# Edge scores of a graph attention layer: A2 in one product of 512 columns per unit, with the heads in a shared PSUM bank

## The diff under test

Before, a batch of four units is 16 products of 128 columns: chunk c of unit m goes to PSUM rows 32c to 32c+31, with a copy of A2 shifted to eight columns of its own for each m. The result, 128x128, lies in the bank that also holds the spread ids of the next unit (`ps_lo`). Now a batch is four products of 512 columns: unit m, all four chunks at once, goes to rows 32m to 32m+31. The result is 128x512 and takes a whole bank, that of the second half of the turned edges (`ps_e[:, 1]`). So TensorE waits for ScalarE's copy of that half before it makes the heads, and turns the next second half only when ScalarE has read the heads; that turn moves behind the ranks. ScalarE reads the heads ahead of the unit's `low`. `raised` and `kept` are one buffer of 128x512 (the buffer `share`, of the index work, lies in it too), the head sum is four products of four columns each, and the scores are put in order as they are copied. VectorE's compare for the next unit no longer waits for `raised`. The scoring of the third part is as it was.

```diff
--- before.py
+++ after.py
@@ -768,9 +768,30 @@
         def batch_heads(pe, o, i, k):
 
             pe.wait_ge(o.mid_ready, i * o.units + k + 1)
-            for n in range(k // BATCH * BATCH, k + 1):
-                last = heads(pe, o, i, n)
+            first = k // BATCH * BATCH
+            if past_unit(o, i, first - 1):
+                pe.wait_ge(o.raised_ready, batch_at(o, i, k))
+            for n in range(first, k + 1):
+                m = n - first
+                last = pe.matmul(o.ps_s[m * COLS:(m + 1) * COLS, :], a2_at[:, 0, :],
+                                 o.mid[:, n % o.mid.shape[1], :, :].rearrange("p c e -> p (c e)"), start=True, stop=True,
+                                 skip_group_check=True)
             return last
+
+        def batch_sums(pe, o, i, k):
+
+            at = k // BATCH * BATCH * UNIT
+            pe.wait_ge(o.kept_ready, batch_at(o, i, k) + 1)
+            for c in range(UNIT):
+                last = pe.matmul(o.ps_sum[:, P + at + c * BATCH:P + at + (c + 1) * BATCH], o.kept[:, c * P:(c + 1) * P],
+                                 same_edge[:, 0:BATCH], start=False, stop=True, skip_group_check=True)
+            return last
+
+        def take_batch(dve, o, i, k):
+
+            n, at = batch_size(o, i, k), k // BATCH * BATCH * UNIT
+            return nc.vector.tensor_copy(score[:, bass.ds(i * (o.units * UNIT) + (o.first * UNIT + at), n * UNIT)].rearrange("p (m c) -> p m c", c=UNIT),
+                                         o.ps_sum[:, P + at:P + at + BATCH * UNIT].rearrange("p (c m) -> p m c", m=BATCH)[:, 0:n, :])
 
         def sum_heads(pe, o, i, k):
 
@@ -788,14 +809,17 @@
             first = k // BATCH * BATCH
             act.wait_ge(o.s_ready, heads_count(o, i, k))
             if past_unit(o, i, first - 1):
-                act.wait_ge(o.kept_ready, batch_at(o, i, k))
-            nc.scalar.activation(o.raised[:], o.ps_s[:, 0:P], ACT.Identity, bias=b2_at[:, 0:1]).then_inc(o.raised_ready, 1)
+                if o.inside:
+                    act.wait_ge(o.sum_made, sum_count(o, i, first - 1))
+                else:
+                    act.wait_ge(o.kept_ready, batch_at(o, i, k))
+            nc.scalar.activation(o.raised[:], o.ps_s[:, 0:o.raised.shape[1]], ACT.Identity, bias=b2_at[:, 0:1]).then_inc(o.raised_ready, 1)
 
         def keep_heads(dve, o, i, k):
 
             first = k // BATCH * BATCH
             dve.wait_ge(o.raised_ready, batch_at(o, i, k) + 1)
-            if past_unit(o, i, first - 1):
+            if not o.inside and past_unit(o, i, first - 1):
                 dve.wait_ge(o.sum_made, sum_count(o, i, first - 1))
             nc.vector.scalar_tensor_tensor(o.kept[:], o.raised[:], SLOPE, o.raised[:], ALU.mult, ALU.max).then_inc(o.kept_ready, 1)
 
@@ -805,7 +829,9 @@
             at = bass.ds(i * (o.units * UNIT) + o.first * UNIT, w)
             dve.wait_ge(o.sum_made, sum_count(o, i, units_left(o, i) - 1))
             if o.inside:
-                nc.vector.tensor_copy(score[:, at], o.ps_sum[:, P:P + w]).then_inc(o.scored, 1)
+                for k in range(0, units_left(o, i), BATCH):
+                    op = take_batch(dve, o, i, k)
+                op.then_inc(o.scored, 1)
             else:
                 dve.wait_ge(mask_chain, 2)
                 nc.vector.tensor_tensor(score[:, at], o.ps_sum[:, P:P + w], weight[:, at], ALU.add).then_inc(o.scored, 1)
@@ -831,8 +857,6 @@
 
             n = o.onehot.shape[1]
             dve.wait_ge(o.lo_spread, spread_count(o, i, k))
-            if o.inside and past_unit(o, i, k - 2) and ended(o, i, k - 2):
-                dve.wait_ge(o.raised_ready, batch_at(o, *ended(o, i, k - 2)) + 1)
             if past_unit(o, i, k - n):
                 dve.wait_ge(o.z_ready, z_count(o, i, k - n))
             nc.vector.tensor_scalar(o.onehot[:, k % n, :, :], o.ps_lo[:, k % o.ps_lo.shape[1], :, :], part[:, 0:1], None, ALU.is_equal
@@ -866,7 +890,8 @@
             lo_all = tmp("lo_all", [P, NG, PER], U8)
             rel_all = tmp("rel_all", [P, NG, PER], U8)
             bkt_all = tmp("bkt_all", [P, NG, PER], U8)
-            share = tmp("share", [P, SEG, PER])
+            raised0 = tmp("raised0", [P, UNIT * P])
+            share = raised0[:].rearrange("p (g j) -> p g j", j=PER)
             edges = tmp("edges", [P, UNROLL, PER, P])
             mixed = tmp("mixed", [P, 2, PER, P])
             hot = tmp("hot", [P, 2, PER, NBK], BF16)
@@ -886,15 +911,15 @@
             ps_early = ps_rank[:, 2 * P:3 * P]
             ps_dve = psum("ps_dve", [P, 512])
             ps_ls = psum("ps_ls", [P, 512])
-            ps_s0 = ps_ls[:, 2 * P:]
+            ps_s0 = ps_e[:, 1, :, :].rearrange("p k e -> p (k e)")
             unit_made = sem("unit_made")
             o = Scores(inside=True, units=BODY, first=0, u_total=INSIDE,
                        u_rows=tmp("u_rows0", [P, RING, UNIT, U0]), q_bits=tmp("q_bits0", [P, RING, BITS * D], BF16),
                        lo_b=tmp("lo_b0", [P, 4, UNIT], BF16), onehot=tmp("onehot0", [P, 2, UNIT, P], BF16),
                        low=tmp("low0", [P, 1, UNIT, P]), mid=tmp("mid0", [P, BATCH, UNIT, P]),
-                       raised=tmp("raised0", [P, P]), kept=tmp("kept0", [P, P]),
+                       raised=raised0, kept=raised0,
                        ps_lo=ps_ls[:, 0:2 * P].bitcast(BF16).rearrange("p (a c e) -> p a c e", a=1, c=UNIT),
-                       ps_z=psum("ps_z0", [P, 1, UNIT, P]), ps_s=ps_s0, ps_sum=ps_s0,
+                       ps_z=psum("ps_z0", [P, 1, UNIT, P]), ps_s=ps_s0, ps_sum=ps_ls[:, 2 * P:],
                        u_in=[sem(f"u_in0_{r}") for r in range(RING)],
                        lo_ready=sem("lo_ready0"), lo_spread=unit_made, one_ready=sem("one_ready0"), z_ready=unit_made,
                        low_ready=sem("low_ready0"), mid_ready=sem("mid_ready0"), s_ready=unit_made,
@@ -1237,13 +1262,15 @@
 
                 @block.tensor
                 def _(pe):
-                    def turn_half(s, u, b):
+                    def turn_half(s, u, b, batch=None):
 
                         if b == 0:
                             pe.wait_ge(edges_in[u], count(s, u, 16))
                             pe.wait_ge(onehot_ready, s + 1)
                         if at_least(s, 1):
                             pe.wait_ge(feats_ready, s * 2 + (b - 1))
+                        if batch is not None:
+                            pe.wait_ge(o.raised_ready, batch_at(o, *batch) + 1)
                         for k in range(HALF):
                             last = pe.transpose(ps_e[:, b, k, :], edges[:, u, b * HALF + k, :], ident[:])
                         return last
@@ -1286,13 +1313,14 @@
                         make_rows(s, u, 2)
                         make_rows(s, u, 3)
 
-                    def unit(i, k):
+                    def unit(s, i, k):
                         if ended(o, i, k - 1):
+                            pe.wait_ge(feats_ready, s * 2 + 2)
                             batch_heads(pe, o, *ended(o, i, k - 1))
                         if has_unit(o, i, k + 1):
                             spread_lo(pe, o, *unit_of(o, i, k + 1))
                         if ended(o, i, k - 2):
-                            sum_heads(pe, o, *ended(o, i, k - 2))
+                            batch_sums(pe, o, *ended(o, i, k - 2))
                         make_z(pe, o, i, k).then_inc(unit_made, 1)
 
                     def sum_early(s, b, q):
@@ -1313,16 +1341,17 @@
                         make_rows(s, u, 0)
                         make_rows(s, u, 1)
                         for n in units[:late]:
-                            unit(*n)
+                            unit(s, *n)
                         if more:
-                            turn_half(s + 1, v, 1)
                             if closes(early):
                                 sum_early(s + 1, early[1], early[2])
                             rank(s + 1, v)
+                            i, k = units[0]
+                            turn_half(s + 1, v, 1, ended(o, i, k - 1))
                         make_rows(s, u, 2)
                         make_rows(s, u, 3)
                         for n in units[late:]:
-                            unit(*n)
+                            unit(s, *n)
 
                     flag = pe.value_load(local_i[0:1, 0:1], min_val=0, max_val=1)
                     with pe.If(flag):
@@ -1336,8 +1365,9 @@
                         pe.wait_ge(row_done, START * HALF)
                         spread_lo(pe, o, 0, 0).then_inc(unit_made, 1)
                         both_steps(pe, both)
+                        pe.wait_ge(feats_ready, 2 * NG)
                         batch_heads(pe, o, LAST_BODY, END).then_inc(unit_made, 1)
-                        sum_heads(pe, o, LAST_BODY, END).then_inc(unit_made, 1)
+                        batch_sums(pe, o, LAST_BODY, END).then_inc(unit_made, 1)
 
                 @block.scalar
                 def _(act):
@@ -1384,9 +1414,9 @@
```

(2 more changed lines are left out.)

## The program it belongs to

```python
h = relu(layernorm(x))                       # x: 12500 x 128
q, k, v, n = h@Wq+bq, h@Wk+bk, h@Wv+bv, h@Wn+bn
eh = edge_attr @ We + be                     # 412500 edges x 64 features
z = leaky_relu(concat(q[src], k[dst], eh) @ A1 + b1, 0.2)   # per edge, 128 values
s = leaky_relu(z @ A2 + b2, 0.2)             # per edge, 8 heads
w = softmax(mean over heads of s, over all edges)
y = n + segment_sum(w * v[dst], src)
out = x + gamma * layernorm(y) + beta
```

## Where the time went without the edit

| what | value |
|---|---|
| time, median of 3 runs (lowest to highest) | 5411.15 us (5410.25 to 5413.9) |
| profiled execution: time / span | 5411.93 us / 5410.2 us |
| busy share PE, PEld, DVE, ACT, POOL | 84%, 67%, 77%, 51%, 59% |
| 400 to 1000 us: busy PE / DVE / ACT / POOL, POOL instructions | 382.99 / 347.23 / 222.41 / 456.46 us, 472 |
| 1000 to 1600 us: the same | 503.76 / 441.04 / 261.89 / 455.67 us, 474 |
| 2800 to 3400 us: the same | 541.94 / 479.72 / 327.32 / 455.89 us, 474 |
| granted TensorE clock, 2800 to 3400 us | 0.99 of full speed |

### Its profile

One profiled execution on the slowest core, in us unless ns is written; L12 is line 12 of the kernel. 1 busy time (PEld: TensorE's weight loads), 2 busy tenths in 40 slices (PEclk: granted clock), 3 DMA queues, 4 the chain that ended last, 5 costly groups with the idle time before them and its releaser, 6 DMA issues. The chain is left out here.

```text
span 5410.2 us, 143976 instructions
## 1 busy us (share of the span) xinstructions
PE 4529.0 (84%) x35480; PEld 3644.0 (67%) x35865; DVE 4144.6 (77%) x11136; ACT 2741.6 (51%) x6463; POOL 3200.4 (59%) x3406
## 2 busy tenths in 40 slices
PE   8656566888888887899989989989889699889888
PEld 3544455666666665677777777777777477788888
DVE  7655555777777776778877877878877588899998
ACT  5333333444444444555555555555555233677777
POOL 3677777777777777777777777777777200000000
PEclk9888888999999999999999999999999899999999
DMA  6788867888888876777877877877877588999998
GB/s 209 186 251 255 253 189 220 267 263 262 266 262 263 251 212 198 227 238 239 245 237 238 245 237 236 246 237 237 245 238 232 162 219 220 259 261 258 263 266 232
DMA packets 1964809, 1288.07 MB, mean 238 GB/s; under 512 B 638970, under 2 KB 1857185, under 8 KB 1964700
## 3 DMA queue, kind: packets, MB, share of 16 engines
q1 hardware_dynamic: 1780245, 838.11, 59.8%
q0 software_dynamic: 154752, 435.99, 21.6%
q10 hardware_dynamic: 29704, 12.84, 0.9%
HBM read 716.22 MB, written 570.23 MB: 238 GB/s over the span
## 5 line engine op out<-in xcount | busy, mean ns | idle before, releaser
L1218 POOL DMA_INDIRECT slots<-rows,slot_i x3224 | 3108.7, 964 | 995.2 <-issue 907.7
L1277 PE MATMUL ps_row<-win,mixed 128*128 128x256 f32 x5840 | 1539.2, 410 | 288.4 <-ACT rows L1357 280.6
L1277 PEld LDWEIGHTS ps_row<-win,mixed 128*128 128x128 f32 x5840 | 1110.3, 203 | 491.4 <-ACT rows L1357 344.1
L1357 ACT ACTIVATE rows<-ps_row 128x512 f32<-128x512 f32 x1460 | 884.9, 606 | 107.6 <-PE ps_row L1277 107.2
L1354 ACT ACTIVATE rows<-lo_all 128x8 f32 (+1 forms) x403 | 87.2, 216 | 1539.8 <-DMA slots<-rows,slot_i 1539.8
L819 ACT ACTIVATE low<-ps_z 128x512 f32<-128x512 f32 x882 | 534.9, 606 | 536.3 <-PE ps_z L751 310.8
L1248 PE MATMUL ps_e<-ident,edges 128*128 128x128 f32 x3224 | 514.6, 285 | 287.7 <-ACT mixed L1346 206.2
L1248 PEld LDWEIGHTS ps_e<-ident,edges 128*128 128x128 f32 x3224 | 417.8, 147 | 456.9 <-ACT mixed L1346 210.9
L847 DVE TENSOR_TENSOR mid<-low,ps_z 128x512 f32<-128x512 f32 x882 | 601.6, 682 | 142.1 <-ACT low L819 114.6
L751 PE MATMUL ps_z<-onehot,q_bits 128*128 128x512 bf16 x2261 | 635.8, 381 | 21.8 <-DVE onehot L838 1.7
L838 DVE TENSOR_SCALAR onehot<-ps_ls,part 128x512 bf16<-128x512 bf16 x654 | 314.7, 481 | 352.6 <-ACT raised L792 184.9
(11 more groups left out here) (209 smaller groups left out, 6457.5 us busy)
## 6 DMA issues: line engine op xcount, KB each, us to landing
u_rows<-slots SPq DMA_DIRECT2D x1176, 258.0 KB, 3.4
edges<-edge_attr_dram SPq DMA_DIRECT2D x403, 256.0 KB
v_own<-slots SPq DMA_DIRECT2D x392, 258.0 KB, 3.8
q_bits<-qb_tab SPq DMA_DIRECT2D x882, 96.0 KB, 3.2
slots<-no_row SPq DMA_DIRECT2D x98, 528.0 KB
slots<-rows,slot_i POOLq DMA_INDIRECT x3224
early_v<-slots SPq DMA_DIRECT2D x196, 258.0 KB
slots<-no_row SPq DMA_DIRECT2D x98, 396.0 KB
```

The lines of the kernel that those rows point to most:

```text
L1218: pool.indirect_dma_start(slots_tab[h], bass.IndirectOffsetOnAxis(slot_i[:, u, j:j + 1], 0), rows[:, u, j, :], None).then_inc(scattered[u] ...
L1277: last = pe.matmul(bank[:, j % 2, :], mixed[:, u % 2, j, :], win[:, u, :], start=True, stop=True)
L1357: nc.scalar.activation(rows[:, u, 2 * k:2 * k + 2, 0:2 * U0].rearrange("p j (a c) -> p j a c", a=2)[:, :, :, 0:D], row_bank(s, k).rearrang ...
```

## Timing with the edit

Run time stayed within half a per cent, up by 0.41%.

The changed kernel took 5432.67 us (median of 8 runs, 5428.97 to 5440.8) against 5410.7 us for the kernel before in the same comparison (median of 8, 5409.11 to 5415.49). The ratio is 1.0041, 95% interval 1.0030 to 1.0052: slower by about 22 us, 16 to 28 us by the interval. The profiled execution took 5429.88 us (before 5411.93 us), its span is 5428.1 us (before 5410.2 us), so the two traces show 17.9 us of it.

A forecast was written before the change was run, and what follows sets the result against it. GpSimd's scatter, one indirect DMA every 1.26 us, was taken to bound the groups; 1 to 2 us of effects per 20.2 us stay hidden, as does the tail, and the third part is unchanged: sum 0 us, 5411 us, range 5405 to 5418.

The forecast's parts named there:

- GpSimd's scatter sets the pace: Between groups 76 and 403: one indirect DMA every 1.26 us, 0.96 us busy, never waiting over 0.3 us for ScalarE's rows.
- the size of the removed work: TensorE's A2 products: little removed, as the 16 overlap at 1.08 us a batch and four wide ones stream as many columns.
- The guess of up to 1 us of delay a batch at the shared bank: Second half of the turned edges, 0.6 us, comes behind the ranks and waits for the heads to be read.
- absorbed as said: In the groups, 1 to 2 us of effects in 20.2 us fit within the 7.3 us that ScalarE waits.
- the longer tail: End of groups: last score copied at 4215.5 us, GpSimd issues until 4245.2 us; about 30 us hide the last batch's tail.
- none of it reaches the scatter: In the groups, the change's 1 to 2 us in 20.2 us leave GpSimd's scatter untouched, so the sum is 0 us.
- A comparison of stretches: GpSimd's scatters in the groups: 474 per 600 us whether TensorE is busy 504 or 542 us; almost without scores, 472.
- The strongest way to slower: Shared bank chains TensorE and ScalarE beyond the step: 0.2 us over in 327 steps gives 5476 us; slower overall 7%.

## Review

### Why the prediction was wrong

The prediction was no change, 5411 us. The measured outcome is slower by 0.41%, 5432.67 us.

**The main cause.** VectorE's slope over the heads reads both of its operands from SBUF, and the change made it 0.68 us long where it was 0.29 us. GpSimd's indirect DMA (the scatter), the instruction that sets the pace of the groups, does not get past its beginning while such an operation runs. Scatters that began inside a slope took up to 1.48 us and not 0.96 us, and ended about 0.83 us behind the end of the slope. Between 1000 and 4200 us, 52 scatters began inside a slope with at least 0.2 us of it left, and they lasted 16.0 us longer in all than at 0.96 us each, against 0.4 us before the change. A held scatter also moves the next one onto `twos`, a 0.37 us operation of the groups' index work with both operands in SBUF, where 1.9 us more were lost than before. All scatters together were busy for 18.4 us more, and the span grew by 17.9 us. With one operand of the slope taken from PSUM and nothing else altered, the changed kernel took 5409.73 us beside a kernel before of 5412.6 us. With such an operation of 0.69 us on SBUF alone added to the kernel before, that one took 5435.03 us, and with one operand of it in PSUM 5412.44 us.

The Trainium skill, "SBUF — State Buffer", section "Who interferes with whom", states that a VectorE instruction with two SBUF inputs contends with a GpSimd instruction that reads SBUF, because its second input comes through a read interface that the two engines share. By that rule the scatter is held if it reads SBUF, where its row numbers lie, and VectorE's long operations with an operand in PSUM don't hold it. The trace of the kernel after agrees: the 52 scatters above took 1.27 us on average, while 409 that began inside one of the two 0.97 us operations with an operand in PSUM, with at least 0.2 us of it left, took 0.97 us at most. Nor did `slot_f<-held`, 1.05 us long, which reads one operand, from SBUF: 225 scatters that began inside it, counted in the same way, took 0.97 us at most. So it is two operands from SBUF that count, and not SBUF as such.

**What held.** That GpSimd's scatter sets the pace was right: it issued one every 1.26 us, and its longer duration is what moved the end. So was the size of the removed work: none. The products with A2 took 1.08 us a batch before and 1.07 us after. The guess of up to 1 us of delay a batch at the shared bank was right too; TensorE waited 0.98 us a batch for the heads to be read. And it was absorbed as said: between 2800 and 3400 us ScalarE's wait for old scatters shrank from 215.7 to 191.9 us and did not vanish. The end of the groups hid the longer tail as well: before, the last score was copied at 4215.7 us and the last scatter ended at 4245.2 us; after, at 4214.7 us and 4263.0 us.

**The step that failed** is "none of it reaches the scatter". It rested on what GpSimd waits for. Engines were taken to touch each other only through semaphores and idle time, and VectorE's slope was priced right at about 0.7 us and then counted as free. But the delay is inside the instruction, as a longer busy time. GpSimd's idle time is 995.1 us after and 995.2 us before, so no list of waits shows it. A comparison of stretches hid it also: in the kernel before, with scores the scatter came as often as without (474 and 472 in 600 us), and the VectorE operations that scoring had added till then either read PSUM or were at most 0.29 us long. That showed how these operations behave, and not that a longer one on SBUF alone is free.

**A sign was in the trace of before.** Of its 3,224 scatters, 128 took over 1.00 us. Most of these began inside VectorE's `twos` (0.37 us, bf16), `fours` (0.27 us) or `kept` (0.28 us), all with both operands in SBUF, and took 1.02 to 1.07 us on average, while between 1000 and 4200 us none of the 0.97 us operations with an operand in PSUM had that effect. Twice, outside the stretch with scores, a scatter began inside a 0.69 us operation on SBUF alone, and was held as long as the changed kernel's later were:

```profile
611.31 0.69 DVE L1466 SCALAR_TENSOR_TENSOR bkt_all<-lo_all,early_v 128x512 uint8<-128x512 uint8 x1
611.36 1.48 POOL L1218 DMA_INDIRECT slots<-rows,slot_i  x1 [0.31 <-ACT rows L1357]
```

With these rows the term could have been sized. The scatter ends 0.84 us behind the operation, so it is held about 0.12 us into its 0.96 us. A slope 0.68 us long catches a scatter that begins at a random point of it, every 1.26 us, and holds it for what is left of the slope behind these 0.12 us. That gives about 0.56 x 0.56 / 2 / 1.26 = 0.12 us for each of 157 slopes, an estimate of 20 us, where 16.0 us were measured.

**The strongest way to slower** that was named, a chain of TensorE and ScalarE longer than the step at the shared bank, is not what happened. With the bank still shared, the time came back in full once the slope's operand was in PSUM.

**What stays open.** The traces show 17.9 us, the median of eight runs 22 us, with an interval from 16 to 28 us; where the rest comes from is not shown. That the loss hangs on how slopes and scatters fall together, and so differs between executions, is a guess. Whether GpSimd is stopped at the reading of the row numbers or at another access was not tried.

### What to carry to other kernels

Where GpSimd issues indirect DMAs on the path that sets the pace, a VectorE operation with two operands in SBUF (f32, bf16 and uint8 were seen here) costs time on it, by its length and not by VectorE's load: 0.68 us cost 0.1 us of scatter each, while the same operation with one operand in PSUM cost nothing. Before such an operation is made longer, look at the spread of the pacing instruction's duration, not only at its waits, and see which operations of the other engines run where it is long. The loss here grew faster than the operation's length: over all scatters that began inside the slope between 1000 and 4200 us, however little of it was left, from 1.0 us at 0.29 us to 16.2 us at 0.68 us.

### What the runs showed that was not expected

A scatter is open to being held only at its beginning: a slope that began 0.08 us before it held it by 0.47 us, and, between 1000 and 4200 us, no slope that began up to 0.2 us behind a scatter's start made that scatter longer than 0.97 us. Three slopes that began 0.01 to 0.02 us before it, by the trace, did not hold it either, and took 0.74 us themselves in place of 0.68 us, as if GpSimd had been first and VectorE had waited. That reading of the two durations is an inference; no run tested it.
